# Statistics of the second layer's first norm taken inside the feed-forward part before it, and the qkv projection's VectorE program written out straight

## The chip, the cores and the metric

The kernel runs on one core of a Trainium2 chip. The metric is the device time of one execution in microseconds. The kernel before took 4527.44 us as the median of three runs (4523.49 to 4529.83). One execution was recorded by the profiler; it took 4526.61 us, with a span of 4524.6 us.

The engines are named as in the profile: PE (TensorE), DVE (VectorE), ACT (ScalarE), POOL (GpSimd) and SP (SyncE, which issues DMAs here).

## The reference, cut to what matters

The model has two layers on 6250 nodes of 256 features and 100000 edges: an attention over the edges and a feed-forward part in each. The end of the first layer and the start of the second are what the change touches.

```python
# layer 0, feed-forward: 3124 of the 6250 nodes (those with the largest weight) get a gated ffn
h = _layernorm(x)
weights = h @ wr + br
sel_idx = top_k(weights, 3125)[1][:3124]
y = (gelu(h[sel_idx] @ w1 + b1) @ w2 + b2) * weights[sel_idx][:, None]
x = x + (zeros_like(h).at[sel_idx].set(y) + h)

# layer 1, attention: a norm over the 256 features of each node, then four projections
h = _layernorm(x)                       # mean, variance, 1/sqrt(var + eps) of the new x
m = h @ W_n2m.T
q, k, v = m @ Wq.T + bq, m @ Wk.T + bk, m @ Wv.T + bv      # 128 wide each
x_r = m @ Wskip.T + bskip
beta = sigmoid(concat([out, x_r, out - x_r]) @ Wbeta.T)    # out: the attention's sums
```

The part of beta's logit that depends on `x_r` alone is a dot product of 128 numbers per node, the skip logit.

## The kernel before, in words

The nodes stand in SBUF as `g.x`, 128 partitions by 50 blocks of 256 floats; 50 blocks are also the unit of all that follows. Three stages lie behind each other: `first_ffn`, `message_weights`, `project`.

**First ffn.** It goes through ten turns of five blocks each. For every block PE computes the hidden layer (L1579) and the `down` product (L1589) into one of two PSUM tiles `f_py`. DVE reads it with a bias added (`output`, L1386) and, since a node's gate is known only after the choice of the 3124, multiplies by the gate and adds to `g.x` later (`gate_output`, L1392). The outputs of turns 0 to 3 are held until the gates are known; 20 of these early outputs are gated then, five at once and one behind each output of turns 4 to 6.

Beside this, DVE sorts the edges (`EdgeSort`), and the order of both is written out by hand. In turns 4, 5 and 6 (`merge_phase`) the order on PE is: the hidden products, eight transposes of sorting data (L451), three `down` blocks, eight more transposes, two `down` blocks. DVE copies the first transposes (L443), does sorting steps (L400, L401) with two outputs between them, offers the sorted data for the second transposes (L438 is the wait that PE then sits in), finishes the third output, copies again, and goes on with the other two. PE may begin a `down` only when DVE has read the output before the last, since there are two tiles `f_py` (L1387 is DVE's signal).

In turns 7 and 8 DVE counts edges for a lookup (L521), three counts ahead of each output, and places the indices (L536 to L538): two batches of ten after turn 7, three after turn 8. POOL gathers with them, 50 indirect DMAs (L546) that begin in each batch when it is placed. In turn 9 DVE finishes five outputs and compares the gathered rows (L555, L557) batch by batch, and L561 ends the stage's work on DVE; SP then shifts the result in three DMAs (L568 to L570).

**Message weights.** SP loads the second layer's weights, PE transposes them (the last at L1813), DVE copies them (L1825), and PE multiplies them together. DVE's program in this stage begins with `Stats.vector`: 50 bn_stats over `g.x` (L198), seven operations on 128 x 50, a square root on ACT, a reciprocal; only then come the copies.

**Projection.** `project` goes block by block: DVE normalises (L265), PE transposes twice (L297), ACT copies (L323), PE multiplies 256 by 512 (L307), and DVE finishes with `rows4` (L2142 to L2147): bias to `x_r`, bias to q, k and v, a product with the skip weights and its sum over 128, q scaled twice (once for `spread`, once for the table). SP stores two tables, and POOL scatters q beside it (L740). Each engine's program is a loop over groups of ten blocks; on DVE and PE the last ten stand straight behind a loop of four iterations. In DVE's loop, addresses by block number are worked out in registers.

Of the kernel before, what the change touches and what calls it, by code (L numbers as in the profile page):

```python
# [8 lines left out]
ALU = mybir.AluOpType  # L9
ACT = mybir.ActivationFunctionType  # L10
AX = mybir.AxisListType
# [4 lines left out]
P = 128  # L16
N = 6250
D = 256
NB = 50
# [7 lines left out]
PU = 10  # L27
# [3 lines left out]
EPS = 1e-5  # L31


class Links:
# [5 lines left out]
    def __init__(self, eng, sem):  # L40
        self.eng, self.sem, self.n, self.turns = eng, sem, 0, 0
# [136 lines left out]
class Stats:  # L178


    def __init__(self, g, s):
        self.g = g
        self.six = s.sb("six", [P, NB * 6])
        self.t = s.sb("t", [P, 3, NB])
        self.dve, self.var_ready, self.std_ready = s.sem("sdve"), s.sem("var_ready"), s.sem("std_ready")

    def vector(self, v):
        g, t, six = self.g, self.t, self.six
        v6 = six[:].rearrange("p (b k) -> p k b", k=6)
        ln = Links(v, self.dve)  # L190
        if g.x_loaded is not None:
            v.wait_ge(g.x_loaded, 16)
            g.x_loaded = None
        with v.Fori(0, NB // PU) as i:
            ln.enter(i, PU)
            for u in range(PU):
                b = i * PU + u
                ln.mark(v.bn_stats(six[:, bass.ds(b * 6, 6)], flat(g.x, D)[:, bass.ds(b * D, D)]))  # L198
            ln.leave(NB // PU)
        ln.settle()  # L200
        ln.mark(v.tensor_tensor(g.mean[:], v6[:, 1, :], v6[:, 4, :], ALU.add))
        ln.mark(v.tensor_tensor(t[:, 0, :], v6[:, 1, :], v6[:, 4, :], ALU.subtract))
        ln.link(v.tensor_tensor(t[:, 1, :], v6[:, 2, :], v6[:, 5, :], ALU.add))
        ln.mark(v.tensor_scalar(g.mean[:], g.mean[:], 0.5, None, ALU.mult))
        ln.mark(v.tensor_scalar(t[:, 1, :], t[:, 1, :], 1.0 / D, EPS, ALU.mult, ALU.add))
        ln.link(v.tensor_tensor(t[:, 0, :], t[:, 0, :], t[:, 0, :], ALU.mult))
        v.scalar_tensor_tensor(out=t[:, 2, :], in0=t[:, 0, :], scalar=0.25, in1=t[:, 1, :],
                               op0=ALU.mult, op1=ALU.add).then_inc(self.var_ready, 1)
        v.wait_ge(self.std_ready, 1)
        ln.link(v.reciprocal(g.rstd[:], t[:, 2, :]))  # L210

    def scalar(self, act):
        act.wait_ge(self.var_ready, 1)
        act.activation(self.t[:, 2, :], self.t[:, 2, :], ACT.Sqrt).then_inc(self.std_ready, 1)


def node_stats(nc, g, name):
# [10 lines left out]


def project(nc, g, name, w, width, out_width, finish, per, tables=(), prepare=None, depth=2,  # L230
            beside=None, ready=None):

# [3 lines left out]
    turns = NB // PU  # L238
    with Stage(nc, name) as s:
        xn = [s.sb(f"xn{k}", [P, D]) for k in range(RING)]  # L240
        out = [s.sb(f"out{k}", [P, max(out_width, 1)]) for k in range(RING)]
# [5 lines left out]
        normed, turned, copied, product, finished, dve = (s.sem(x) for x in (  # L247
            "normed", "turned", "copied", "product", "finished", "dve"))
        stored = s.sems("stored", RING)
        with s.block() as block:  # L250
# [3 lines left out]
            @block.vector  # L254
            def _(v):
                ln = Links(v, dve)
                v.sem_inc(finished, RING)

                def norm(i, u):
                    b = i * PU + u  # L260
                    v.wait_ge(finished, i * PU + (u + 1))
                    if prepare is not None:
                        prepare(v, b, xn[u % RING]).then_inc(normed, 1)
                        return
                    v.tensor_scalar(xn[u % RING][:], rows(b), g.mean[:, bass.ds(b, 1)], g.rstd[:, bass.ds(b, 1)],  # L265
                                    ALU.subtract, ALU.mult).then_inc(normed, 1)

                def blocks(i, final=False):
                    for u in range(PU):
                        if u + 2 < PU or not final:  # L270
                            norm(i, u + 2)
                        v.wait_ge(product, i * PU + (u + 3))
                        if tables:
                            v.wait_ge(stored[u % RING], (i * (PU // RING) + (u // RING + 1)) * (16 * len(tables)))
                        if ready is not None:
                            ready(v, i, u)
                        b = i * PU + u
                        finish(v, ln, u % 2, b, rows(b), xn[u % RING], po[u % 2], out[u % RING]).then_inc(finished, 1)

                norm(0, 0)  # L280
                norm(0, 1)
                with v.Fori(0, turns - 1) as i:
                    ln.enter(i, PU * per)
                    blocks(i)
                    ln.leave(turns - 1)
                blocks(turns - 1, final=True)
                v.wait_ge(finished, NB + RING)

# [935 lines left out]
def first_ffn(nc, g, s, w1, b1, w2, b2, got, kept, sort, beside):  # L1224
# [7 lines left out]
    turns = NB // SUPER  # L1232
# [25 lines left out]
    lookup = Lookup(nc, g, s, sort, room, xnt[:].rearrange("p a k n -> p (a k n)")[:, 0:NB * P])  # L1258
# [32 lines left out]
    with s.block() as block:  # L1291
# [23 lines left out]
        def _(v):  # L1315
# [73 lines left out]
            def gate_output(i, j):  # L1389
                n = i * SUPER + j  # L1390
                v.wait_ge(doubled, n + 1)
                ln.mark(v.scalar_tensor_tensor(out=g.x[:, n, :], in0=place_of(n), scalar=gates[:, n:n + 1],  # L1392
                                               in1=g.x[:, n, :], op0=ALU.mult, op1=ALU.add))

            def finish_output(i, j):
                output(i, j)
                gate_output(i, j)
                if i < KNOWN + 3:
                    gate_early(1)

# [149 lines left out]
            for j in range(SUPER):  # L1550
                finish_output(9, j)
                if j >= 2:
                    lookup.compare(v, ln, j - 2)
            for k in (3, 4):
                lookup.compare(v, ln, k)
            lookup.finish(v, ln)
            ln.settle()

# [204 lines left out]
MSG = 128  # L1763
# [6 lines left out]
def message_weights(nc, g, w, bias, wedge, wback, wout, wskip):  # L1770
# [3 lines left out]
    with Stage(nc, "mw") as s:  # L1774
# [8 lines left out]
        pa, pb, pc, pd, pe_ = s.ps("pa"), s.ps("pb"), s.ps("pc"), s.ps("pd"), s.ps("pe")  # L1783
        pf = s.ps("pf")
        got, turned, copied, made, dve = (s.sem(x) for x in ("got", "turned", "copied", "made", "dve"))
        stats = Stats(g, s)
        I = g.ins
        with s.block() as block:
            @block.scalar
# [330 lines left out]
def l1_gnn(nc, g):  # L2120

    W = MSG + 2 * HEADS
    scale = float(1.0 / np.sqrt(np.float32(OUTC)))
    qtable = nc.dram_tensor("qtable", (NP, MSG), F32, kind="Internal").ap()
    kvtable = nc.dram_tensor("kvtable", (NP, 2 * MSG), F32, kind="Internal").ap()
    sums = g.msg_sums
    xr, wback, wout, wskip = g.room[:].rearrange("p (b m) -> p b m", m=MSG), g.wback, g.wout, g.wskip
    with Stage(nc, "g1") as s:
        last = s.sb("last", [P, W])
        wedge = s.sb("wedge", [RAD, P])  # L2130
        qlane = s.sb("qlane", [P, MSG])
        with Stage(nc, "g1p") as s1:
            w = s1.sb("w", [P, 2, 4 * MSG])
            bias = s1.sb("bias", [P, 4 * MSG])
            message_weights(nc, g, w, bias, wedge, wback, wout, wskip)

            q = s1.sb("q", [P, NB, MSG])
            junk = [s1.sb(f"junk{k}", [P, MSG]) for k in range(2)]

            def rows4(v, ln, h, b, rows, xn, po, out):  # L2140
                x_r = g.room[:, bass.ds(b * MSG, MSG)]
                ln.mark(v.tensor_tensor(x_r, po[:, 3 * MSG:], bias[:, 3 * MSG:], ALU.add))  # L2142
                ln.link(v.tensor_tensor(out[:], po[:, 0:3 * MSG], bias[:, 0:3 * MSG], ALU.add))
                ln.link(v.tensor_tensor(junk[h][:], x_r, wskip[:], ALU.mult))
                ln.mark(v.tensor_reduce(g.skip[:, bass.ds(b, 1)], junk[h][:], AX.X, ALU.add))
                ln.mark(v.tensor_scalar(flat(q, MSG)[:, bass.ds(b * MSG, MSG)], out[:, 0:MSG], scale, None, ALU.mult))
                return v.tensor_scalar(out[:, 0:MSG], out[:, 0:MSG], scale, None, ALU.mult)  # L2147

            spread = Spread(nc, g, "qs", MSG, MSG, g.dstf, C, g.start, g.end, g.qfirst, zeroed=True)
            with spread.s:  # L2150
                project(nc, g, "qkv", w, 4 * MSG, 3 * MSG, rows4, 5, [(qtable, 0, MSG), (kvtable, MSG, 3 * MSG)],
                        beside=lambda pool, finished: spread.scatter(pool, finished, q))
                spread.fetch(qtable, qlane)
        with Stage(nc, "g1e") as s1:
            keep = s1.sb("keep", [P, C])
            reset = s1.sb("reset", [P, C])
            boundaries(nc, g, "bnd1", g.dstf, C, reset, keep)
            attend_edges(nc, g, s1, wedge, keep, reset, qlane, g.qfirst, kvtable, sums, last)
        carry_in(nc, g, "car1", g.dstf, C, last, MSG, HEADS, sums)
# [1104 lines left out]
```

## Time and profile before

| | before |
|---|---|
| runs, median (lowest to highest) | 4527.44 us (4523.49 to 4529.83) |
| profiled execution: its own time, span | 4526.61 us, 4524.6 us |
| PE busy | 2543.2 us (56%) |
| DVE busy | 3305.9 us (73%) |
| ACT busy | 1896.7 us (42%) |
| POOL busy | 2832.1 us (63%) |

Busy time is a sum over the whole span, in which stages with different limits follow each other. The stages of this text lie between about 1550 and 1930 us: the ffn's turns 4 to 9 until 1780, the weights until 1812, the projection after that. In the tables of the trace, "idle before" is the time that an engine stood still ahead of a row, and the arrow names what ended it; DVEq, PEq are the sequencers of these engines, which is where a signal without arithmetic comes from.

### The profile page before, as it was taken

Reading aid. Unit: us, or ns where it says so; the run is one execution under the profiler, and the core shown is the slowest. Engines: PE = TensorE matmul, PEld = TensorE weight load, DVE = VectorE, ACT = ScalarE, POOL = GpSimd, SP = SyncE. Lnnn points to the kernel's source line nnn. Section 1 sums busy time; section 2 is a strip of 40 time slices with the busy share of each in tenths; the row PEclk is TensorE's granted clock in tenths of the full one; section 3 lists DMA queues with packets and bytes.
Section 4 is the critical chain, followed back from the end, with each engine's and each line's share of the span. In section 5 each row is a group of like instructions: output and inputs, shape, how many; then the busy total and the mean of one; then the engine's idle time right before and its main releaser. Section 6 shows DMA issues by size and latency. Waiting matters only on the chain. (4 is left out here: it accounts for less than half of the span.)

```text
span 4524.6 us, 47678 instructions
## 1 busy us (share of the span) xinstructions
PE 2543.2 (56%) x9616; PEld 1841.0 (41%) x9616; DVE 3305.9 (73%) x9688; ACT 1896.7 (42%) x6036; POOL 2832.1 (63%) x2820
## 2 busy tenths in 40 slices
PE   0522221121118995955555555534689999999924
PEld 0311111111116774334444444423456676776613
DVE  8658788887766785869888888986456666666647
ACT  2134444444426432147777777763422232322203
POOL 3567777777742004467777777743467777777752
PEclk9965555555559998955555555555689999999967
DMA  3268888888855701356666666643022222222226
GB/s 99 70 223 316 302 315 298 313 303 313 307 189 200 324 10 39 108 191 211 216 215 224 222 221 222 220 145 100 11 60 62 58 64 54 63 58 63 63 86 231
DMA packets 246042, 767.64 MB, mean 170 GB/s; under 512 B 69090, under 2 KB 133980, under 8 KB 216092
## 3 DMA queue, kind: packets, MB, share of 16 engines
q1 hardware_dynamic: 121244, 518.93, 30.1%
q0 software_dynamic: 115632, 237.42, 19.2%
q10 hardware_dynamic: 8912, 8.79, 0.6%
q14 instruction: 202, 1.65, 0.1%
q8 instruction: 52, 0.85, 0.1%
HBM read 479.47 MB, written 285.46 MB: 169 GB/s over the span
## 5 line engine op out<-in xcount | busy, mean ns | idle before, releaser
L1917 POOL DMA_INDIRECT g1e_kv<-kvtable,g_src x782 | 829.0, 1060 | 242.9 <-issue 235.5
L2229 POOL DMA_INDIRECT x1l_ge<-rtable,x1e_src x832 | 803.0, 965 | 269.4 <-issue 252.0
L1013 POOL DMA_INDIRECT g0e_zg<-ztable,g_src x782 | 790.6, 1011 | 243.8 <-issue 237.6
L1989 ACT ACTIVATE g1e_kv<-g1e_kv 128x32 f32<-128x32 f32 x3128 | 690.0, 315 | 0.0
L1943 PE MATMUL g1e_pe<-g_wedge,g1e_eat 64*128 64x128 f32 x1564 | 414.9, 439 | 451.1 <-DVE g1e_kv L2026 429.0
L1943 PEld LDWEIGHTS g1e_pe<-g_wedge,g1e_eat 64*128 64x128 f32 x1564 | 350.3, 324 | 535.5 <-issue 526.9
L1122 PE MATMUL g0e_pt<-g0e_dg,g0e_xn 128*128 128x128 f32 x200 | 60.3, 457 | 752.3 <-ACT g0e_dg L1151 722.5
L1102 DVE SCALAR_TENSOR_TENSOR g0e_ob<-g0e_ob,g0e_wd,g0e_zg 128x256 f32<-128x256 f32 x782 | 381.7, 488 | 42.3 <-ACT g0e_zg L1182 15.8
L2457 PE MATMUL x1l_py<-x1e_w,l_room 128*128 128x256 f32 x1600 | 386.3, 385 | 28.3 <-DVE x1l_yb L2296 28.3
L1122 PEld LDWEIGHTS g0e_pt<-g0e_dg,g0e_xn 128*128 128x128 f32 x200 | 47.0, 323 | 779.9 <-ACT g0e_dg L1151 748.9
L2457 PEld LDWEIGHTS x1l_py<-x1e_w,l_room 128*128 128x128 f32 x1600 | 304.4, 193 | 113.9 <-DVE x1l_yb L2296 41.1
L2447 PE MATMUL x1l_ph<-x1l_xt,x1e_w 128*128 128x320 f32 x1280 | 349.4, 432 | 0.0
L1182 ACT ACTIVATE g0e_zg<-g0e_zg,g0e_wd 128x256 f32<-128x256 f32 x782 | 316.9, 495 | 1.5
L2026 DVE TENSOR_TENSOR g1e_kv<-g1e_kv,g1e_pe 128x1024 f32<-128x1024 f32 (+1 forms) x230 | 227.4, 1054 | 120.2 <-DMA g1e_kv<-kvtable,g_src 119.8
L2466 PE MATMUL x1l_pt<-x1l_tbl,x1l_hot 128*128 128x400 f32 x768 | 294.5, 509 | 14.0 <-DVEq L2319 13.6
L2447 PEld LDWEIGHTS x1l_ph<-x1l_xt,x1e_w 128*128 128x128 f32 x1280 | 243.2, 190 | 105.3
L1071 DVE CUSTOM_DVE_ANT_0 g0e_ea<-g0e_ea,g0e_wew 128x256 f32<-128x256 f32 x782 | 274.8, 416 | 7.7 <-DMA g0e_ea<-in_edge_attr 7.7
L2531 ACT ACTIVATE l_room<-x1l_ph,x1e_b 128x320 f32<-128x320 f32 x320 | 168.0, 527 | 255.7 <-PE x1l_ph L2447 255.7
L2015 DVE SCALAR_TENSOR_TENSOR g1e_qd<-g1e_qd,g1e_keep 128x128 f32<-128x128 f32 x781 | 268.2, 343 | 1.4 <-DVE g1e_ob L2073 0.2
L2073 DVE SCALAR_TENSOR_TENSOR g1e_ob<-g1e_ob,g1e_keep,g1e_kv 128x132 f32<-128x132 f32 x736 | 255.6, 347 | 2.5 <-ACT g1e_kv L1989 0.8
L1960 ACT ACTIVATE g1e_eat<-g1e_pt 64x512 f32<-64x512 f32 (+1 forms) x230 | 119.4, 520 | 279.6 <-PE g1e_pt L1931 279.6
L546 POOL DMA_INDIRECT f_xnt<-keys,f_lk_gi x50 | 49.7, 995 | 293.9 <-DVE f_lk_gi L538 279.3
(480 smaller groups left out, 5377.4 us busy)
## 6 DMA issues: line engine op xcount, KB each, us to landing
gat_sums<-g0e_ob SPq DMA_DIRECT2D x46, 2193.0 KB, 8.4
g0e_ea<-in_edge_attr SPq DMA_DIRECT2D x46, 2176.0 KB, 14.5
msg_sums<-g1e_ob SPq DMA_DIRECT2D x46, 1156.0 KB, 4.5
qfirst<-f_zero SPq DMA_DIRECT2D x46, 1088.0 KB, 27.6
g1e_qd<-qfirst SPq DMA_DIRECT2D x46, 1088.0 KB, 5.4
expert_outputs<-x1l_yb SPq DMA_DIRECT2D x40, 640.0 KB, 3.0
g1e_ea<-in_edge_attr SPq DMA_DIRECT2D x46, 544.0 KB
x1g_y<-expert_outputs SPq DMA_DIRECT2D x9, 2560.0 KB, 14.0
```

What stands on the lines that cost most here:

```text
L1013: pool.indirect_dma_start(zg[h][:, k, :], None, ztable, bass.IndirectOffsetOnAxis(ap=g.src[:, col:col + 1], axis=0)).then_inc(z_got[h], 16)
L1071: ins = v.tensor_tensor_reduce(ea[h][:, k, :], ea[h][:, k, :], wew[:], 1.0, 0.0, ALU.mult, ALU.add, ew[:, k:k + 1])
L1102: ins = v.scalar_tensor_tensor(out=ob[h][:, k, 0:D], in0=before[:, 0:D], scalar=wd[h][:, 0, k:k + 1], in1=zg[h][:, k, 0:D], op0=ALU.mult, ...
L1182: act.activation(zg[h][:, k, 0:D], zg[h][:, k, 0:D], ACT.Copy, scale=wd[h][:, 1, k:k + 1]).then_inc(scaled[h], 1)
L1917: pool.indirect_dma_start(kv[t % KV][:, k, 0:2 * MSG], None, kvtable, bass.IndirectOffsetOnAxis(ap=g.src[:, col:col + 1], axis=0)).then_in ...
L1943: ins = pe.matmul(pe_[gi][:, z * P:(z + 1) * P], eat[n % 2][:, z * P:(z + 1) * P], wedge[:], start=True, stop=True)
L1989: ins = act.activation(vv, vv, ACT.Copy, scale=kv[t % KV][:, k, 2 * MSG + a:2 * MSG + a + 1])
L2015: return v.scalar_tensor_tensor(out=qd[t % 2][:, k, :], in0=before, scalar=keep[:, col:col + 1], in1=qd[t % 2][:, k, :], op0=ALU.mult, op1 ...
L2229: pool.indirect_dma_start(ge[k][:, c, :], None, table, bass.IndirectOffsetOnAxis(ap=src[:, col:col + 1], axis=0)).then_inc(got[k], 16)
L2447: ins = pe.matmul(ph[u % 4][:, 0:hw], w1[:, k, ch * P:(ch + 1) * P], xt[:, k, z * hw:(z + 1) * hw], start=(k == 0), stop=(k == 1))
L2457: ins = pe.matmul(py[n % 2][:, 0:D], ht[q % 2][:, c, j * P:(j + 1) * P], w2[:, q * HC + c, :], start=(c == 0), stop=(c == HC - 1))
L2466: ins = pe.matmul(pt[c % 2][:, 0:BLKS * F], hot[c // HALF][:, k, c % HALF * P:(c % HALF + 1) * P], tbl[:, k, :], start=(k == 0), stop=(k = ...
```

## The change

Three things change. First, `gate_output` notes each gated block, and `moments` takes up to two bn_stats of noted blocks behind each output, leaving the newest one for the next time; `close_moments`, ahead of the last compare, does what is left and the seven operations on 128 x 50. Their results lie in tiles that the choice no longer needs (`f_over`, `f_keys`), and mean and variance go to `g.mean` and `g.rstd`. Second, in the weight stage `Stats(given=True)` does only the square root and the reciprocal, ahead of the copies. Third, DVE's four iterations of ten blocks in the projection become forty written blocks (`straight`), and product and sum of the skip logit become one call, whose sum goes to `g.skip[:, b:b + 1]`. PE, ACT and SP keep their loops there.

```diff
 class Stats:
     def vector(self, v):
+        if self.given:
+            v.sem_inc(self.var_ready, 1)
+            v.wait_ge(self.std_ready, 1)
+            ln = Links(v, self.dve)
+            ln.link(v.reciprocal(self.g.rstd[:], self.g.rstd[:]))
+            return
...
-                with v.Fori(0, turns - 1) as i:
-                    ln.enter(i, PU * per)
-                    blocks(i)
-                    ln.leave(turns - 1)
+                if straight:
+                    for i in range(turns - 1):
+                        blocks(i)
+                else:
...
+            def moments(left):
+
+                for n, count in due[:max(len(due) - left, 0)][:2]:
+                    ln.settle(count)
+                    ln.mark(v.bn_stats(all6[:, n * 6:(n + 1) * 6], g.x[:, n, :]))
+                    due.remove((n, count))
...
             def finish_output(i, j):
                 output(i, j)
                 gate_output(i, j)
+                moments(1)
                 if i < KNOWN + 3:
                     gate_early(1)
...
-            for k in (3, 4):
-                lookup.compare(v, ln, k)
+            lookup.compare(v, ln, 3)
+            close_moments()
+            lookup.compare(v, ln, 4)
...
-        stats = Stats(g, s)
+        stats = Stats(g, s, given=True)
...
-                ln.link(v.tensor_tensor(junk[h][:], x_r, wskip[:], ALU.mult))
-                ln.mark(v.tensor_reduce(g.skip[:, bass.ds(b, 1)], junk[h][:], AX.X, ALU.add))
+                ln.mark(v.tensor_tensor_reduce(junk[h][:], x_r, wskip[:], 1.0, 0.0, ALU.mult, ALU.add, g.skip[:, b:b + 1]))
```

DVE's order in turn 4, first output, before and after. `so_sort` is the sorting data, `f_py` PE's product, `f_gates` the gates.

```order
L400 TENSOR_TENSOR so_sort<-so_sort 128x64x8
L401 TENSOR_TENSOR so_sort<-so_sort 128x64x8
L1386 TENSOR_TENSOR f_xnt<-f_py,f_b 128x256
L1392 SCALAR_TENSOR_TENSOR g_x<-f_xnt,f_gates,g_x 128x256 x2
L400 TENSOR_TENSOR so_sort<-so_sort 128x128x4
```

```order
L412 TENSOR_TENSOR so_sort<-so_sort 128x64x8
L413 TENSOR_TENSOR so_sort<-so_sort 128x64x8
L1398 TENSOR_TENSOR f_xnt<-f_py,f_b 128x256
L1404 SCALAR_TENSOR_TENSOR g_x<-f_xnt,f_gates,g_x 128x256
L1415 BN_STATS f_over<-g_x 128x6 x2
L1404 SCALAR_TENSOR_TENSOR g_x<-f_xnt,f_gates,g_x 128x256
L412 TENSOR_TENSOR so_sort<-so_sort 128x128x4
```

Two bn_stats stand between the output's own gating and that of an early output, ahead of the next sorting step; so it is behind all 15 outputs of turns 4 to 6.

The end of turn 8 on DVE, where the last output is followed by the placing (`f_lk_gi` are the indices that POOL gathers with):

```order
L1386 TENSOR_TENSOR f_xnt<-f_py,f_b 128x256
L1392 SCALAR_TENSOR_TENSOR g_x<-f_xnt,f_gates,g_x 128x256
L536 TENSOR_SCALAR f_lk_c<-f_lk_c 128x4
L537 TENSOR_SCALAR f_lk_c<-f_lk_c 128x10
L538 CAST f_lk_gi<-f_lk_c 128x10
```

```order
L1398 TENSOR_TENSOR f_xnt<-f_py,f_b 128x256
L1404 SCALAR_TENSOR_TENSOR g_x<-f_xnt,f_gates,g_x 128x256
L1415 BN_STATS f_over<-g_x 128x6
L548 TENSOR_SCALAR f_lk_c<-f_lk_c 128x4
L549 TENSOR_SCALAR f_lk_c<-f_lk_c 128x10
L550 CAST f_lk_gi<-f_lk_c 128x10
```

One bn_stats stands between the gating and the placing; the other outputs of turn 8 have one each as well, ahead of the next three counts.

A block of the projection's loop on DVE, before and after (ISA and REGISTER_ALU rows have no work on data, but for the ISA rows with tiles: these are the call that multiplies and sums, and its second part):

```order
L265 TENSOR_SCALAR qkv_xn<-g_x,g_mean,g_rstd 128x256
L2142 ISA
L2142 TENSOR_TENSOR l_room<-qkv_po,g1p_bias 128x128
L2143 TENSOR_TENSOR qkv_out<-qkv_po,g1p_bias 128x384
L48 REGISTER_ALU
L2144 TENSOR_TENSOR g1p_junk<-l_room,l_wskip 128x128
L48 REGISTER_ALU
L2145 ISA
L2145 TENSOR_REDUCE l_skip<-g1p_junk 128x1
L2146 REGISTER_ALU
L2146 TENSOR_SCALAR g1p_q<-qkv_out 128x128
L2147 TENSOR_SCALAR qkv_out<-qkv_out 128x128
```

```order
L273 TENSOR_SCALAR qkv_xn<-g_x,g_mean,g_rstd 128x256
L2181 TENSOR_TENSOR l_room<-qkv_po,g1p_bias 128x128
L2182 TENSOR_TENSOR qkv_out<-qkv_po,g1p_bias 128x384
L2183 ISA g1p_junk,l_skip<-l_room,l_wskip 128x128
L2183 ISA l_skip 128x1
L2184 TENSOR_SCALAR g1p_q<-qkv_out 128x128
L2185 TENSOR_SCALAR qkv_out<-qkv_out 128x128
```

The order of the data operations is the same, without the register rows between them; the sum's second part stands directly behind the call.

## Rows read from the trace of the kernel before

**Rows 1.** Windows: start:end us, span, busy of PE, PEld, DVE, ACT, POOL, clock, DMA, GB/s.

```profile
1556.00:1697.00 141.00, 136.33 (x587) 107.84 (x586) 117.72 (x201) 40.62 (x74) 0.00 (x0) 0.99 0.03 11
1646.20:1649.60 3.40, 3.40 (x10) 2.68 (x9) 3.33 (x6) 0.00 (x0) 0.00 (x0) 0.50 0.03 5
```

**Rows 2.** Timeline of PE, ffn: start, us, line, operation, count [idle before <-releaser].

```profile
1568.58 1.09 PE L451 MATMUL f_trip<-g_ident,so_sort 128*128 128x128 f32 x8 [0.53 <-DVEq L438]
...
1606.02 1.09 PE L451 MATMUL f_trip<-g_ident,so_sort 128*128 128x128 f32 x8 [0.97 <-DVEq L438]
1606.94 7.07 PE L1589 MATMUL f_py<-f_w,f_ht 128*128 128x256 f32 x32
...
1644.78 1.09 PE L451 MATMUL f_trip<-g_ident,so_sort 128*128 128x128 f32 x8 [2.30 <-DVEq L438]
1645.71 8.76 PE L1589 MATMUL f_py<-f_w,f_ht 128*128 128x256 f32 x32
...
1688.19 3.69 PE L1589 MATMUL f_py<-f_w,f_ht 128*128 128x256 f32 x16 [0.87 <-DVEq L1387]
```

**Rows 3.** Timeline of DVE, ffn turns 5 to 9.

```profile
1594.72 1.22 DVE L443 COPY so_sort<-f_trip 128x1024 f32<-128x1024 f32 x1 [6.12 <-PE f_trip L451]
...
1712.60 0.42 DVE L1386 TENSOR_TENSOR f_xnt<-f_py,f_b 128x256 f32<-128x256 f32 x1 [10.06 <-PE f_py L1589]
...
1774.06 1.49 DVE L555 TENSOR_TENSOR f_xnt<-f_xnt,g_nodeid 128x1280 f32<-128x1280 f32 x1 [8.43 <-DMA f_xnt<-keys,f_lk_gi]
```

**Rows 4.** Timeline of POOL, the gathers.

```profile
1732.89 0.94 POOL L546 DMA_INDIRECT f_xnt<-keys,f_lk_gi  x1 [8.86 <-DVE f_lk_gi L538]
```

**Rows 5.** Groups by line, DVE, weight stage: operation, count | busy us, mean ns | idle before.

```profile
L198 DVE BATCH_NORM_STATS2 mw_six<-g_x x50 | 16.4, 409 | 6.3 <-PEq L105 6.3
```

**Rows 6.** Timeline of DVE, dot products over 256 elements in the ffn.

```profile
1464.25 0.42 DVE L1356 CUSTOM_DVE_ANT_0 f_room<-g_x,f_wr 128x256 f32<-128x256 f32 x1
1464.59 0.08 DVE L1356 DVE_READ_ACCUMULATOR2_ANT f_dots<- 128x1 f32 x1
1464.59 0.42 DVE L1356 CUSTOM_DVE_ANT_0 f_room<-g_x,f_wr 128x256 f32<-128x256 f32 x1
```

**Rows 7.** Timeline of PE and DVE, weight stage.

```profile
1793.89 0.63 PE L1813 MATMUL mw_pc<-g_ident,mw_m2n 128*128 128x128 f32 x2
...
1802.11 0.69 DVE L1825 COPY mw_fourt<-mw_pa 128x512 f32<-128x512 f32 x1
```

**Rows 8.** Timeline of DVE, projection.

```profile
1816.34 0.29 DVE L2142 TENSOR_TENSOR l_room<-qkv_po,g1p_bias 128x128 f32 x1 [4.68 <-PE qkv_po L307]
...
1838.87 0.41 DVE L265 TENSOR_SCALAR qkv_xn<-g_x,g_mean,g_rstd 128x256 f32 x1 [0.44 <-DVE qkv_out L2147]
...
1909.59 0.29 DVE L2142 TENSOR_TENSOR l_room<-qkv_po,g1p_bias 128x128 f32<-128x128 f32 x1 [0.35 <-PE qkv_po L307]
...
1910.38 0.29 DVE L2144 TENSOR_TENSOR g1p_junk<-l_room,l_wskip 128x128 f32<-128x128 f32 x1
...
1910.90 0.22 DVE L2146 TENSOR_SCALAR g1p_q<-qkv_out 128x128 f32<-128x128 f32 x1
...
1911.52 0.29 DVE L2142 TENSOR_TENSOR l_room<-qkv_po,g1p_bias 128x128 f32<-128x128 f32 x1
...
1926.13 0.29 DVE L2142 TENSOR_TENSOR l_room<-qkv_po,g1p_bias 128x128 f32<-128x128 f32 x1 [0.20 <-PE qkv_po L307]
```

**Rows 9.** Timeline of PE, first layer's projection (z) at a loop's end, then qkv.

```profile
206.22 0.44 PE L297 MATMUL z_pt<-g_ident,z_xn 128*128 128x128 f32 x2
...
1830.19 1.88 PE L307 MATMUL qkv_po<-g1p_w,qkv_xt 128*128 128x512 f32 x4
...
1832.18 1.88 PE L307 MATMUL qkv_po<-g1p_w,qkv_xt 128*128 128x512 f32 x4
...
1839.34 0.44 PE L297 MATMUL qkv_pt<-g_ident,qkv_xn 128*128 128x128 f32 x2 [0.82 <-DVE qkv_xn L265]
...
1922.34 3.75 PE L307 MATMUL qkv_po<-g1p_w,qkv_xt 128*128 128x512 f32 x8
```

More of the change, by code:

```diff
@@ L178, with __init__ @@
 class Stats:
[L181 to L184, printed above, removed]
+    def __init__(self, g, s, given=False):
+        self.g, self.given = g, given
+        if not given:
+            self.six = s.sb("six", [P, NB * 6])
+            self.t = s.sb("t", [P, 3, NB])
         self.dve, self.var_ready, self.std_ready = s.sem("sdve"), s.sem("var_ready"), s.sem("std_ready")
     def vector(self, v):
+        if self.given:
[4 more added lines that the diff above has]
+            return
         g, t, six = self.g, self.t, self.six
@@ L213, in scalar @@
         act.wait_ge(self.var_ready, 1)
-        act.activation(self.t[:, 2, :], self.t[:, 2, :], ACT.Sqrt).then_inc(self.std_ready, 1)
+        var = self.g.rstd[:] if self.given else self.t[:, 2, :]
+        act.activation(var, var, ACT.Sqrt).then_inc(self.std_ready, 1)
 def node_stats(nc, g, name):
@@ L230, in project @@
 def project(nc, g, name, w, width, out_width, finish, per, tables=(), prepare=None, depth=2,
-            beside=None, ready=None):
+            beside=None, ready=None, straight=False):
     turns = NB // PU
@@ L281, in _ @@
                 norm(0, 1)
-                with v.Fori(0, turns - 1) as i:
-                    ln.enter(i, PU * per)
-                    blocks(i)
-                    ln.leave(turns - 1)
+                if straight:
+                    for i in range(turns - 1):
+                        blocks(i)
+                else:
+                    with v.Fori(0, turns - 1) as i:
+                        ln.enter(i, PU * per)
+                        blocks(i)
+                        ln.leave(turns - 1)
                 blocks(turns - 1, final=True)
@@ L1393, in gate_output, with close_moments @@
                                                in1=g.x[:, n, :], op0=ALU.mult, op1=ALU.add))
+                due.append((n, ln.n))
+            due = []
+            all6 = over[:].rearrange("p a b -> p (a b)")[:, 0:NB * 6]
+            def moments(left):
[3 more added lines that the diff above has]
+                    due.remove((n, count))
+            def close_moments():
+                while due:
+                    moments(0)
+                ln.settle()
+                k6 = all6.rearrange("p (b k) -> p k b", k=6)
+                ln.mark(v.tensor_tensor(keys[:, 0, :], k6[:, 1, :], k6[:, 4, :], ALU.subtract))
+                ln.mark(v.tensor_tensor(keys[:, 1, :], k6[:, 2, :], k6[:, 5, :], ALU.add))
+                ln.link(v.tensor_tensor(keys[:, 2, :], k6[:, 1, :], k6[:, 4, :], ALU.add))
+                ln.mark(v.tensor_tensor(keys[:, 0, :], keys[:, 0, :], keys[:, 0, :], ALU.mult))
+                ln.mark(v.tensor_scalar(keys[:, 1, :], keys[:, 1, :], 1.0 / D, EPS, ALU.mult, ALU.add))
+                ln.link(v.tensor_scalar(g.mean[:], keys[:, 2, :], 0.5, None, ALU.mult))
+                ln.mark(v.scalar_tensor_tensor(out=g.rstd[:], in0=keys[:, 0, :], scalar=0.25, in1=keys[:, 1, :],
+                                               op0=ALU.mult, op1=ALU.add))
             def finish_output(i, j):
@@ L2150, in l1_gnn @@
             with spread.s:
-                project(nc, g, "qkv", w, 4 * MSG, 3 * MSG, rows4, 5, [(qtable, 0, MSG), (kvtable, MSG, 3 * MSG)],
-                        beside=lambda pool, finished: spread.scatter(pool, finished, q))
+                project(nc, g, "qkv", w, 4 * MSG, 3 * MSG, rows4, None, [(qtable, 0, MSG), (kvtable, MSG, 3 * MSG)],
+                        beside=lambda pool, finished: spread.scatter(pool, finished, q), straight=True)
                 spread.fetch(qtable, qlane)
```

## The prediction

> **What bounds the kernel now.** The page comes first: no engine is busy over the whole span, so a gain has to be read stretch by stretch, in the three that the diff touches. I read them in the order of the program: busy time by stage, PE's timeline, DVE's, POOL's, then the weight stage, then the projection.
>
> The first ffn, turns 4 to 9. From 1556 to 1697 us PE is busy 136.3 of 141 us and DVE 117.7 [rows 1]: PE is the bound and DVE has 23 us over. But PE's few gaps are DVE's doing. Before the second transposes of turns 4, 5 and 6 PE sits 0.53, 0.97 and 2.30 us for DVE's offer, and before the last `down` of turn 7 0.87 us for DVE to have read an output [rows 2]. In the other direction DVE waits 6.12 us for the transposes that open the next turn, 10.06 us for the first output of turn 8, and 8.43 us for the last gathers [rows 3]. POOL then sets the end: its second batch of gathers starts when DVE has placed it, after 8.86 us of idling [rows 4], and the last compare waits for that batch. So the chain is: PE through turn 7, DVE from turn 8's first output (1712.60) to the placing that starts POOL at 1732.89 [rows 3, 4], POOL to the end.
>
> The weight stage. DVE takes 50 bn_stats first, 16.4 us [rows 5], and comes to the copy at L1825 only at 1802.11, although PE's transposes, which that copy reads, ended at 1793.89 + 0.63 = 1794.52 [rows 7]. DVE is the bound there.
>
> The projection. L2142 opens DVE's part of a block: 1816.34 to 1926.13 are 49 intervals in 109.79 us, 2.24 each [rows 8]. In the last ten blocks, which are straight already, DVE goes from 1909.59 to 1911.52, 1.93 us, when it waits for nothing [rows 8]. PE goes from one block's matmuls to the next in 1.99 us where it waits for nothing (1830.19 to 1832.18), and at a turn of the loops it waits 0.82 us for DVE's normalised rows [rows 9]. Looped DVE blocks are longer than 1.93, so DVE sets the pace and PE is close behind.
>
> **The change, part by part.**
> *Statistics into the ffn.* 50 bn_stats are added. Fifty in a row keep DVE busy for 16.4 us though one lasts 0.409, so they overlap and one costs DVE (16.4 - 0.4)/49 = 0.33 us [rows 5]. The waits they carry are for outputs gated at least one output earlier, so they are met. Which lie on the chain?
> - Turns 4 to 6: each output takes two (one for itself, one for an early gate). Two outputs stand ahead of the offer, so four bn_stats, 1.32 us, come on top of each of PE's three gaps: 12 on the chain. The other three outputs of a turn lie behind the offer; their six make DVE later by 2.0, in all 3.3 us, against 6.12 less about 1.0 for the transposes themselves: covered.
> - Turn 7: the output that PE waits for has two outputs before it, four bn_stats: 16. The five behind it end before turn 8's first output, for which DVE waits 10.06.
> - Turn 8: one behind each of five outputs, DVE back to back, the placing behind them: 21.
> - Turn 9: five, then one more and seven operations on 128x50, at most 8 x 0.41 = 3.3 us, within the 8.43 of waiting for gathers: free.
> So 21 x 0.33 = +6.9 us. POOL's first batch moves by 12 + 9 = 21 as well, so its 8.86 us of slack stays. If all 21 cost their full 0.41: +8.6. If DVE's idle time hid all but the five of turn 8: +1.7. I take 6.9: the waits that would hide more stand on the other side of PE.
>
> *PE's clock.* The gaps become 1.85, 2.29, 3.62 and 2.19 us. After the present gap of 2.30 the granted clock was 0.50, the lower of the two levels, from 1646.2 to 1649.6 [rows 1], and the same 32 matmuls took 8.76 us instead of 7.07 [rows 2]; after 0.53, 0.87 and 0.97 it stayed up. Of the three gaps that grow to about 2, I count on one such fall more: +1.7 us, between 0 and 3 x 1.69 = 5.1. The Trainium skill ("TensorE: Matmul & The Clock Gate", HAM oscillation) says that idle gaps make the clock fall and that the price is paid at every fall; the trace agrees, with 1.69 us for one. [...]
>
> *Weight stage.* The bn_stats and seven small operations go; the square root and the reciprocal stay, but come at the stage's start, while PE still waits for weights. DVE then copies when PE is done, at 1794.6 instead of 1802.11: -7.5 us, less than half of the 16.4 that DVE sheds there. Late next are the weight DMAs that release PE. A lower bound is the same -7.5 with nothing more; should PE's matmuls, now closer behind its transposes, run at the upper clock, perhaps 1 more.
>
> *Projection.* The loop's jump on DVE goes (an idle of 0.44 at L265 each time [rows 8]), with it the register instructions, and a multiply and a reduction become one call. It is two instructions still: the main one and a read of the accumulator. No row has it at 128 elements. At 256 the next one starts 0.34 us later [rows 6]; today's two take 1910.38 to 1910.90, 0.52 [rows 8]. From above 0.34, from below half of it, 0.17: DVE's block falls from 1.93 to between 1.58 and 1.75, and I take 1.65, the middle; even 1.75 is 0.24 below PE's 1.99. So PE becomes the bound: 47 x 1.99 and twice 3.75/2 = 1.88 for the last two blocks, which have no transposes to share PE with [rows 9], 97.3 us, against 109.79: -12.5. PE's own loop keeps its four jumps. Their cost lies between nothing and the 0.82 that is DVE's today; in the first projection, whose DVE also loops, PE passes the end of an iteration with no idle at all (206.22, [rows 9]), so I take 0.05 each: -12.3 in all, between -9.2 and -13.4 (a pace of 1.97). POOL's scatter (0.98 us) and SP's two stores are well under 1.99 a block.
>
> Sum: 6.9 + 1.7 - 7.5 - 12.3 = -11.2. The profiled execution took 4526.61 us (span 4524.6 and 2.0 around it): 4515.4. The runs' median is 4527.44, 0.8 above: **4516** us. The bounds together give 1.7 + 0 - 8.5 - 13.4 = -20.2 and 8.6 + 5.1 - 7.5 - 9.2 = -3.0.
>
> **Rivals.**
> - *Every gap drops the clock and PE's jumps cost.* For it: 2.19 and 2.29 are next to 2.30. Against: 1.85 is untried, and 206.22 shows no jump. With half of 0.82 a jump the projection gains 10.8, and 6.9 + 5.1 - 7.5 - 10.8 = -6.3: 4521, no change that can be told.
> - *The fused call saves nothing and PE does not take over.* Blocks go as the last ten do now, (1926.13 - 1909.59)/8 = 2.07 each [rows 8]: 49 x 2.07 = 101.4, -8.4; the sum is -7.3: 4520. For it: these ten are straight already. Against: their long intervals begin with PE waiting for DVE, and DVE gets shorter.
> - *The moments hide.* +1.7 and no fall: -18: 4509. Against: rows 2, where PE already waits for DVE.
> - *Slower: DVE's straight program starves for code.* Forty blocks of seven instructions come where ten were looped. If every block waited once as at a jump now, 0.44 [rows 8], DVE would be at 2.1 and nothing turns; it decides from a stall of 0.6 us a block (1.65 + 0.6 = 2.25, where the projection no longer pays the 1.1 that ffn and weight stage cost together), and at 1.0 a block the projection takes 49 x 2.65 = 130 us, +20, the sum +21: 4548. Against: the ffn's code on DVE is straight, and so are the last ten blocks; neither shows an idle that ends in nothing.
> The Trainium skill ("Runtime: NRT & Kernel Launch", Instruction fetch mechanics) has code streamed ahead in sequence, mostly hidden, and a taken branch as what breaks it. The idle at the jump agrees (0.44 us, L265), and straight blocks show none; by it the slow rival falls away and PE's four jumps keep a price, up to 4 x 0.82 in place of 0.2: 4519.
>
> **How the numbers follow.** Under 0.2% (9 us) this kernel's measurement can't be told from no change: the three runs lie 6 us apart. Forecast with nought to two falls: 0.58. All falls and jumps: 0.22. No take-over by PE: 0.11. Moments hidden: 0.05. Slower: 0.04. The forecast lies on the faster side of 4518.4 nine times in ten, the hidden case always, the two cases of small gain once in ten: 0.52 + 0.05 + 0.03 = 0.60 faster; 0.36 the same; 0.04 slower. The range takes in the bounds but for the slow case and the outermost tip of the hidden one: 4508 to 4524; the forecast alone 4511 to 4520.
>
> **What would show it.** Right: 50 new bn_stats of 0.41 us; PE idle before the second transposes near 1.9, 2.3 and 3.6 us, before turn 7's last `down` near 2.2; the clock at 0.50 behind some of these; POOL's second batch about 7 to 9 us later, still idling near 9 before it; in the weight stage the copy directly behind PE's transposes; in the projection 1.97 to 1.99 us a block, DVE waiting for PE in every block and PE for nobody. Wrong: PE's gaps unchanged (the moments are free), DVE without waits in the projection (PE did not take over), DVE idle there with no releaser (code), or an end of the ffn that moved with something other than POOL's second batch.

## The result, and the profile after

The changed kernel took 4508.03 us as the median of five runs (4507.19 to 4518.14); the kernel before, beside it, 4529.83 (4523.49 to 4535.34). The ratio is 0.9957 (95% interval 0.9947 to 0.9968), 14 to 24 us less. In a second comparison, beside other kernels, it was 0.9977 (0.9964 to 0.9989), 5 to 16 us less. It is faster, by more than the forecast's 11 us in the first and by about that in the second.

The two profiled executions, 4526.61 and 4514.83 us, differ by 11.8, but that agrees with the forecast by chance. I cut each execution at four events: PE's first hidden product of turn 4, SP's first shift DMA, DVE's first bias of the projection, DVE's first memset of the edge stage.

| us | ffn, turns 4 to 9 | weights | projection | sum | all the rest |
|---|---|---|---|---|---|
| before | 238.16 | 38.94 | 123.12 | 400.22 | 4126.4 |
| after | 241.62 | 31.37 | 109.65 | 382.64 | 4132.2 |
| difference | +3.46 | -7.57 | -13.47 | -17.58 | +5.8 |

The three stretches lose 17.6 us; the rest, where the code is the same, was 5.8 longer in this one execution. That is its usual spread: in four later executions of nearly the same kernel (e9 and e10 below) it took between 4121.6 and 4132.1. So the sum has to be checked stretch by stretch.

The timeline of PE in the changed kernel, turns 4 to 7, answers [rows 2] (columns as there):

```profile
1571.40 1.09 PE L463 MATMUL f_trip<-g_ident,so_sort 128*128 128x128 f32 x8 [1.25 <-DVEq L450]
...
1609.56 1.09 PE L463 MATMUL f_trip<-g_ident,so_sort 128*128 128x128 f32 x8 [1.69 <-DVEq L450]
...
1649.04 1.09 PE L463 MATMUL f_trip<-g_ident,so_sort 128*128 128x128 f32 x8 [3.02 <-DVEq L450]
...
1649.97 7.07 PE L1628 MATMUL f_py<-f_w,f_ht 128*128 128x256 f32 x32
...
1687.30 3.69 PE L1628 MATMUL f_py<-f_w,f_ht 128*128 128x256 f32 x16 [0.51 <-DVEq L1399]
...
1692.51 3.69 PE L1628 MATMUL f_py<-f_w,f_ht 128*128 128x256 f32 x16 [1.53 <-DVEq L1399]
```

The three gaps before the transposes grew by 0.72 us each, not by 1.32, and the clock stayed up behind the longest, where it had fallen before: 7.07 us for the 32 matmuls in place of 8.76. DVE's timeline around the first of these gaps shows why 0.72:

```profile
1564.63 0.42 DVE L1398 TENSOR_TENSOR f_xnt<-f_py,f_b 128x256 f32<-128x256 f32 x1
1565.20 0.48 DVE L1404 SCALAR_TENSOR_TENSOR g_x<-f_xnt,f_gates,g_x 128x256 f32<-128x256 f32 x1
1565.61 0.74 DVE L1415 BATCH_NORM_STATS2 f_over<-g_x 128x6 f32<-128x256 f32 x2
1566.27 0.47 DVE L1404 SCALAR_TENSOR_TENSOR g_x<-f_xnt,f_gates,g_x 128x256 f32<-128x256 f32 x1
1566.65 0.68 DVE L412 TENSOR_TENSOR so_sort<-so_sort 128x512 f32<-128x512 f32 x1
...
1570.63 0.42 DVE L1398 TENSOR_TENSOR f_xnt<-f_py,f_b 128x256 f32<-128x256 f32 x1
1571.20 0.48 DVE L1404 SCALAR_TENSOR_TENSOR g_x<-f_xnt,f_gates,g_x 128x256 f32<-128x256 f32 x1
1571.61 0.74 DVE L1415 BATCH_NORM_STATS2 f_over<-g_x 128x6 f32<-128x256 f32 x2
1572.27 0.47 DVE L1404 SCALAR_TENSOR_TENSOR g_x<-f_xnt,f_gates,g_x 128x256 f32<-128x256 f32 x1
```

PE's transposes begin at 1571.40. In DVE's order the offer that releases them stands behind the last of these rows; in time it comes before the second output's bn_stats (1571.61) have begun. A bn_stats itself costs what was forecast: two of them lengthen the first output's part by 0.66 (1565.61 to 1566.27).

On POOL the second group of gathers answers [rows 4], on DVE the copy of the weight stage [rows 7] and blocks of the projection [rows 8]:

```profile
1738.85 0.95 POOL L558 DMA_INDIRECT f_xnt<-keys,f_lk_gi  x1 [8.80 <-DVE f_lk_gi L550]
```

```profile
1779.60 1.49 DVE L567 TENSOR_TENSOR f_xnt<-f_xnt,g_nodeid 128x1280 f32<-128x1280 f32 x1 [6.61 <-DMA f_xnt<-keys,f_lk_gi]
...
1800.46 0.69 DVE L1864 COPY mw_fourt<-mw_pa 128x512 f32<-128x512 f32 x1 [9.56 <-PE mw_pc L1852]
...
1903.20 0.29 DVE L2181 TENSOR_TENSOR l_room<-qkv_po,g1p_bias 128x128 f32<-128x128 f32 x1 [0.26 <-PE qkv_po L319]
1903.41 0.55 DVE L2182 TENSOR_TENSOR qkv_out<-qkv_po,g1p_bias 128x384 f32<-128x384 f32 x1
1903.99 0.29 DVE L2183 CUSTOM_DVE_ANT_0 g1p_junk<-l_room,l_wskip 128x128 f32<-128x128 f32 x1
1904.21 0.08 DVE L2183 DVE_READ_ACCUMULATOR2_ANT l_skip<- 128x1 f32 x1
1904.21 0.23 DVE L2184 TENSOR_SCALAR g1p_q<-qkv_out 128x128 f32<-128x128 f32 x1
1904.35 0.22 DVE L2185 TENSOR_SCALAR qkv_out<-qkv_out 128x128 f32<-128x128 f32 x1
1904.48 0.41 DVE L273 TENSOR_SCALAR qkv_xn<-g_x,g_mean,g_rstd 128x256 f32<-128x256 f32 x1
1905.19 0.29 DVE L2181 TENSOR_TENSOR l_room<-qkv_po,g1p_bias 128x128 f32<-128x128 f32 x1 [0.30 <-PE qkv_po L319]
```

The copy now waits for PE's transposes. In the projection DVE waits for PE in every block; the 49 intervals take 96.54 us, 1.970 each, and the call with its sum takes 0.22 us of DVE (1903.99 to 1904.21) where two operations took 0.52. PE's timeline in the same stretch has no idle; from one block's matmuls to the next's it takes 1.99 and 1.94 us in turn here, and 1.97 each in the middle of the stretch:

```profile
1824.50 1.88 PE L319 MATMUL qkv_po<-g1p_w,qkv_xt 128*128 128x512 f32 x4
1826.22 0.44 PE L309 MATMUL qkv_pt<-g_ident,qkv_xn 128*128 128x128 f32 x2
1826.49 1.88 PE L319 MATMUL qkv_po<-g1p_w,qkv_xt 128*128 128x512 f32 x4
1828.21 0.39 PE L309 MATMUL qkv_pt<-g_ident,qkv_xn 128*128 128x128 f32 x2
1828.43 1.88 PE L319 MATMUL qkv_po<-g1p_w,qkv_xt 128*128 128x512 f32 x4
```

### The profile page after: what moved, and what is told of

Same layout as the page of the kernel before. It is cut to its first block and busy times, and to the rows that moved or that the text cites. A ratio compares the mean times of both kernels' runs of the same rounds, so it can differ in the third digit from the quotient of the medians.

```text
span 4513.0 us, 47275 instructions
## 1 busy us (share of the span) xinstructions
PE 2535.8 (56%) x9616; PEld 1837.0 (41%) x9616; DVE 3292.1 (73%) x9688; ACT 1897.3 (42%) x6036; POOL 2841.6 (63%) x2820
## 5 line engine op out<-in xcount | busy, mean ns | idle before, releaser
L2504 PE MATMUL x1l_pt<-x1l_tbl,x1l_hot 128*128 128x400 f32 x768 | 296.0, 511 | 13.7 <-DVEq L2357 13.2
```

The costliest lines, as they stand in the source:

```text
L2504: ins = pe.matmul(pt[c % 2][:, 0:BLKS * F], hot[c // HALF][:, k, c % HALF * P:(c % HALF + 1) * P], tbl[:, k, :], start=(k == 0), stop=(k = ...
```

## The experiments

The stretches of all of them, in us (the ffn's turns 4 to 7 apart), each from one profiled execution, e9 and e10 from two:

| | turns 4 to 7 | ffn | weights | projection | sum |
|---|---|---|---|---|---|
| before | 152.48 | 238.16 | 38.94 | 123.12 | 400.22 |
| after | 154.72 | 241.62 | 31.37 | 109.65 | 382.64 |
| r1_after_again | 154.73 | 241.68 | 31.17 | 109.86 | 382.71 |
| e1_ffn_only | 154.73 | 241.81 | 31.45 | 123.06 | 396.32 |
| e2_proj_only | 152.53 | 238.13 | 38.61 | 109.79 | 386.53 |
| e3_straight_unfused | 154.72 | 241.81 | 31.16 | 117.29 | 390.26 |
| e4_no_skip | 157.20 | 244.12 | 30.91 | 107.67 | 382.70 |
| e5_settle_offer | 163.96 | 250.88 | 31.57 | 110.17 | 392.62 |
| e6_moved | 152.72 | 238.07 | 31.41 | 110.07 | 379.55 |
| e8_best | 148.29 | 226.34 | 31.17 | 109.43 | 366.94 |
| e9_gap6_short (a, b) | 154.04, 154.05 | 241.36, 241.39 | 31.35, 31.42 | 109.93, 109.92 | 382.64, 382.73 |
| e10_gap6_long (a, b) | 154.62, 154.65 | 243.50, 243.56 | 30.97, 30.97 | 109.47, 109.43 | 383.94, 383.96 |

**The changed kernel again** (no edit).

> The changed kernel once more, beside the other three of this set. Theory, the stretch from turn 4 to the edge stage is the same in every execution but for falls of PE's clock: 382.6 us, or 1.7 to 2.4 more with a fall behind the gap of 3.02 us; what differs between executions lies ahead of it and behind it. Rival, the stretch itself varies as the whole time does, by 5 us and more.

382.71 in place of 382.64, while the whole was 62 us longer (4570.43 as the median, beside 4580.27 for the kernel before). The theory holds: the stretches repeat, the rest varies. The interval of this comparison begins at 0.9964; the stretches' 17.6 us alone would give 0.9962, which lies inside the first interval and just outside this one.

**The parts apart.** e1 takes back the projection, e2 takes back ffn and weight stage.

```diff
# e1_ffn_only
-                project(..., rows4, None, ..., straight=True)
+                project(..., rows4, 5, ...)
# and multiply and reduce apart, as before
# e2_proj_only
-                moments(1)
...
-            close_moments()
...
-        stats = Stats(g, s, given=True)
+        stats = Stats(g, s)
```

> The moments in the ffn and the short weight stage of the change, with the projection as it was before (looped, multiply and reduce apart). I read three stretches: ffn (PE's first hidden product of turn 4 to SP's first shift DMA: 238.16 us before, 241.62 in the changed kernel), weights (from there to DVE's first bias of the projection: 38.94 and 31.37), projection (from there to the first memset of the edge stage: 123.12 and 109.65). Theory, the parts add: 241.6, 31.4 and 123.1, so 4.1 us less than before, a ratio of 0.999; the ffn may differ by 1.7 for a fall of the clock more or less. Rival, the gain of the whole (19 us by the ratio, 11.6 by the two profiled executions) sits in part behind these stages: the stretches the same, but the time 8 us or more below before.

> The projection of the change alone, the ffn and the weight stage as before. Theory, the parts add: ffn 238.2, weights 38.9, projection 109.7, so 13.5 us less than before, a ratio of 0.997. Rival, the straight program gives or costs something in the stages behind it (it leaves less code to load): the stretches the same, the time more than 5 us away from that.

Each stretch is that of the kernel whose code it has, to 0.4 us: the parts add. By time e1 is 0.9994 (0.9985 to 1.0004) and e2 0.9978 (0.9965 to 0.9992); -3.9 and -13.7 us would be 0.9991 and 0.9970, inside both intervals. For a gain or loss behind the stretches, the rival, there is no sign, but intervals 9 and 12 us wide would not show a small one.

**What the single call gives.**

```diff
# e3_straight_unfused
-                ln.mark(v.tensor_tensor_reduce(junk[h][:], x_r, wskip[:], 1.0, 0.0, ALU.mult, ALU.add, g.skip[:, b:b + 1]))
+                ln.link(v.tensor_tensor(junk[h][:], x_r, wskip[:], ALU.mult))
+                ln.mark(v.tensor_reduce(g.skip[:, bass.ds(b, 1)], junk[h][:], AX.X, ALU.add))
# e4_no_skip: neither, but a memset of g.skip at b == 0
```

> The change without its single call for the skip logit: multiply and reduce apart, forty blocks straight. Theory: a DVE block of 1.93 us is too near to PE's 1.97 for PE to set the pace alone; the blocks go as the last ten of the kernel before, 2.07 us each, and the projection takes 49 x 2.07 + 13.3 = 114.8 us, 5.1 more than the changed kernel. Rival, the straight program alone makes PE the bound, and the single call gives nothing: 1.97 us a block, 109.7 us.

> The change without the skip logit at all (left out; its tile is cleared once). Theory, PE is the bound of the projection: 1.97 us a block and 109.7 us, as with the logit, DVE only waits 0.2 us longer in each block. Rival, the chain through DVE (normalise, transpose, copy, product, bias) still sets the pace: 0.2 us a block less, 1.76, and 99.6 us for the stretch.

Straight alone brings the projection from 123.12 to 117.29, 2.12 us a block, slower than the 2.07 taken from the last ten blocks of before, so 2.5 us above the 114.8 expected; the single call brings the other 7.6. DVE's timeline in e3 alternates:

```profile
1836.76 0.29 DVE L2181 TENSOR_TENSOR l_room<-qkv_po,g1p_bias 128x128 f32<-128x128 f32 x1 [0.24 <-PE qkv_po L319]
...
1838.77 0.29 DVE L2181 TENSOR_TENSOR l_room<-qkv_po,g1p_bias 128x128 f32<-128x128 f32 x1
...
1841.00 0.29 DVE L2181 TENSOR_TENSOR l_room<-qkv_po,g1p_bias 128x128 f32<-128x128 f32 x1 [0.24 <-PE qkv_po L319]
```

In every second block DVE shows no wait (2.01), and in the next it waits 0.24 (2.23). Of two engines this close neither sets a clean pace. In e4, which leaves the skip logit out, DVE loses another 0.22 us a block and waits 0.46 in each; the stretch loses 2.0 us, 0.04 a block, not the 0.2 of the rival. So PE is the bound of the changed projection, with a remnant of 0.04 that still hangs on DVE.

**When the offer leaves.**

```diff
                 finish_output(i, 1)
+                ln.settle()
                 sort.offer()
                 finish_output(i, 2)
```

> One wait added to the changed kernel: in turns 4 to 6 DVE waits for all its work ahead of the offer before it gives the signal. Theory, the signal leaves when DVE's sequencer comes to it, which is once the read of the second output has ended, with two gatings and two bn_stats still to run; with the wait it comes behind these, 1.5 us later: gaps of 2.75, 3.2 and 4.5 us in place of 1.25, 1.69 and 3.02, and the ffn 4.5 us longer (246.1, and 1.7 to 2.4 more for each fall of the clock). Rival, the signal has always come behind the work ahead of it, and two bn_stats cost 0.72 a gap for another reason: no gap moves.

Its PE timeline:

```profile
1574.39 1.97 PE L463 MATMUL f_trip<-g_ident,so_sort 128*128 128x128 f32 x8 [2.70 <-DVEq L450]
...
1615.48 1.97 PE L463 MATMUL f_trip<-g_ident,so_sort 128*128 128x128 f32 x8 [3.14 <-DVEq L450]
...
1657.84 1.97 PE L463 MATMUL f_trip<-g_ident,so_sort 128*128 128x128 f32 x8 [4.47 <-DVEq L450]
```

The gaps grew by 1.45 each, to what the theory said. The signal is an instruction with no wait of its own, and DVE gives it when it comes to it, while two gatings and two bn_stats that stand ahead of it have not ended. The clock fell behind all three (1.97 in place of 1.09 us for eight transposes): 9.2 us in all, 4.3 of gaps and 4.9 of clock. The falls made turns 4, 5 and 6 longer by 1.5, 1.4 and 2.4 us, and turn 7 gave 0.4 back.

**The bn_stats where DVE idles.**

```diff
 def finish_output(i, j):
-                moments(1)
+                if i < KNOWN + 3 and j or i == turns - 1:
+                    moments(1)
...
             lookup.place(v, ln, 1)
+            catch_up(len(due))
...
             for k in range(2, 5):
                 lookup.place(v, ln, k)
+            catch_up(len(due))
```

> The changed kernel with its bn_stats put where DVE idles: none behind the first outputs of turns 4 to 6 and in turns 7 and 8, what has gathered by then behind the placing at the end of turn 7 (16) and of turn 8 (5). Theory, the bn_stats ahead of the offer, in turn 7 and in turn 8 are all that the ffn lost: gaps of 0.53, 0.97, 2.30 and 0.87 again, ffn 236.5 us without a fall of the clock (238.2 with one as before), 5.1 less than the changed kernel, and weights and projection as there: 31.4 and 109.7. Rival, the bn_stats take time wherever they stand (they delay turn 8's first output or the last gathers): the ffn stays near 241.

The gaps were 0.60, 1.04, 2.37 and 0.88, and the ffn took 238.07 us, with the fall of the clock behind the third gap as in the kernel before (8.76 us for the 32 matmuls). So the 50 bn_stats cost nothing there that shows, but for 0.07 us that stays in each of the three gaps ahead of the transposes, and the 3.5 us of the changed ffn came from those ahead of PE's waits and in turn 8, less the fall of the clock that was missing there. By time it can't be told from the changed kernel: 0.9977 (0.9964 to 0.9990).

**What decides the fall.** e9 leaves out `moments(1)` at turn 6's first output, e10 at those of turns 4 and 5; what is left out is taken later.

> What decides whether PE's clock falls behind the third gap? The changed kernel without the two bn_stats behind the first output of turn 6 (they are taken later): gaps of 1.25, 1.69 and 2.30 us, the third as long as in the kernel before but 1.4 us later in the stage. Theory, its place decides (2.30 fell at its place in three executions of three, 3.02 ended later and fell in one of five): no fall, 32 matmuls behind it in 7.07 us, turns 4 to 7 in 154.0 us. Rival, the kind of gap decides (2.30 falls wherever it stands): 8.7 us, and 155.7 for the turns.

> The same kernel again, since one fall or none says little: the theory of the place forecasts 154.0 us for turns 4 to 7, its rival 155.7.

> The other way round: the changed kernel without the bn_stats behind the first outputs of turns 4 and 5 (taken later), so that the third gap is 3.02 us long and begins where that of the kernel before began. Theory of the place: the clock falls behind it, 8.7 us for the 32 matmuls and turns 4 to 7 in 155.0 us. Rival: a gap of 3.02 does as it did in four executions of five, no fall, 7.07 us and 153.3.

> The same kernel again: the theory of the place forecasts 155.0 us for turns 4 to 7, its rival 153.3.

The PE timeline of e9 (first execution) and of e10 (first execution):

```profile
1647.92 1.09 PE L463 MATMUL f_trip<-g_ident,so_sort 128*128 128x128 f32 x8 [2.37 <-DVEq L450]
1648.85 7.07 PE L1629 MATMUL f_py<-f_w,f_ht 128*128 128x256 f32 x32
```

```profile
1646.42 1.91 PE L463 MATMUL f_trip<-g_ident,so_sort 128*128 128x128 f32 x8 [3.02 <-DVEq L450]
1648.12 7.97 PE L1629 MATMUL f_py<-f_w,f_ht 128*128 128x256 f32 x32
```

And windows of the granted clock (its column is the third from the end) in e10 (first execution), over the transposes and first matmuls behind the gap, and in the changed kernel at the like place:

```profile
1646.50:1649.00 2.50, 2.50 (x11) 2.31 (x12) 2.35 (x8) 0.00 (x0) 0.00 (x0) 0.51 0.00 0
```

```profile
1650.40:1653.80 3.40, 3.40 (x17) 3.00 (x16) 3.22 (x7) 0.00 (x0) 0.00 (x0) 1.00 0.02 5
```

In four executions of four the fall went with the place and not with the length. At the place of the kernel before, the third gap cost a fall in five executions of five (before, e2, e6, e10 twice), whether 2.30 or 3.02 us long; 1.4 us later it cost a fall in only one of seven (after, r1, e1, e3, e9 twice without, e4 with), though in e9 it was as short as 2.37 and in the others 3.02. But the place alone does not settle it: up to this gap e4 has the same code as after, r1, e1 and e3, which had no fall. And since the gaps of turns 4 and 5 are what moved the place, it can't be told from their lengths. Why the outcome went with it stays open. The Trainium skill ("TensorE: Matmul & The Clock Gate", HAM oscillation) has idle gaps make the clock fall; e5 agrees with three falls in three gaps of 2.70 to 4.47 us, while the gap of 3.02 in the changed kernel passed without one in both executions, so here an idle gap of that size did not decide by itself.

**A version that beats both.** e6, and in DVE's order: ahead of the offer only the first output's read; two counts ahead of each output of turn 7, ten ahead of turn 8's first and one behind each; the third batch of gathers placed after turn 8's second output, the fourth after its fourth; two compares ahead of turn 9's outputs.

```diff
-                finish_output(i, 0)
+                output(i, 0)
                 for b in lanes[2:]:
                     sort.stage(2 ** b)
-                finish_output(i, 1)
                 sort.offer()
+                output(i, 1)
+                gate_output(i, 0)
+                gate_early(1)
...
+            counts_of(10)
             for j in range(SUPER):
-                for _ in range(3):
-                    next(work)
                 finish_output(8, j)
+                counts_of(1)
+                if j == 1:
+                    lookup.place(v, ln, 2)
+                if j == 3:
+                    lookup.place(v, ln, 3)
```

> The kernel above with DVE's order mended further: in turns 4 to 6 only the read of the first output stands ahead of the offer, in turns 7 and 8 the counts are spread so that DVE is not late (two ahead of each output of turn 7, ten ahead of turn 8's first), POOL's third, fourth and fifth batches are placed one by one during turn 8, and the first two compares stand ahead of turn 9's outputs. Theory, DVE's lateness is all that PE and POOL waited for: no gap on PE but up to 0.9 us in turn 6, POOL without an idle between its 50 gathers (50 x 1.25 = 62.5 us), ffn about 224 to 226 us, 16 to 18 less than the changed kernel; the whole 33 us below the kernel before, a ratio of 0.993. Rival, the gathers or the compares wait for something else (ACT's part of the counts, the outputs of turn 9): POOL idles again, and the ffn stays at 232 or more.

PE's and POOL's timelines of it:

```profile
1643.36 1.09 PE L463 MATMUL f_trip<-g_ident,so_sort 128*128 128x128 f32 x8 [0.89 <-DVEq L450]
...
1670.35 1.98 PE L522 MATMUL f_trip<-so_sort,g_ones 128*128 128x512 f32 x4 [1.76 <-DVE so_sort L516]
```

```profile
1721.90 0.94 POOL L558 DMA_INDIRECT f_xnt<-keys,f_lk_gi  x1 [0.30 <-issue]
1723.14 0.94 POOL L558 DMA_INDIRECT f_xnt<-keys,f_lk_gi  x1 [0.30 <-issue]
```

The last gather of the second batch and the first of the third follow each other in 1.24 us: the idle of 8.80 is gone. The ffn takes 226.34 us, the sum is 33.3 less than before, and by time the ratio is 0.9934 (0.9918 to 0.9950), faster than both. The ffn is 0.3 over the forecast: a gap of 1.76 us that I had not foreseen opened before turn 7's `down` products (L522), where DVE is late with the sorted data; no run shows which of its operations make it late.

## Why the prediction was right or wrong

- *Weight stage.* Forecast -7.5, measured -7.57, with the copy behind PE's transposes. Right.
- *Projection.* Forecast -12.3, measured -13.47, of which 13.25 lies in the 49 intervals. The take-over by PE happened. The pace was mis-sized: 1.970 us a block, the lower bound of the text, and not 1.99: that was one interval of [rows 9], and in the changed kernel intervals of 1.99 and 1.94 take turns at both ends of the stretch, around 1.97 in its middle. Without the single call the rival of no take-over would have come about: e3's 117.29 us lie near its 2.07 a block. The four jumps of PE cost nothing that shows: no row of PE in the 50 blocks has an idle. The Trainium skill ("Runtime: NRT & Kernel Launch", Instruction fetch mechanics) has a taken branch stall the fetch when its target is not in the code already loaded; PE's rows show no price for its jumps here. Of the straight program starving for code there is no sign either.
- *Statistics in the ffn.* The step "four bn_stats ... come on top of each of PE's three gaps: 12 on the chain" failed. It read the offer from the order of DVE's program, as if a signal came when the work ahead of it has ended. It comes when it is reached: in each of turns 4 to 6 two bn_stats of four stood ahead of it in time, so 6 on the chain and not 12 (3 x 0.72 = 2.2 us measured, 4.0 forecast). e5 shows the cause. The trace of the kernel before showed it already: PE's transposes of 1568.58 [rows 2] begin while the gatings of the second output, in DVE's timeline from 1568.45 to 1569.33, still run. I had not put the two timelines beside each other. DVE's rows:

```profile
1567.88 0.42 DVE L1386 TENSOR_TENSOR f_xnt<-f_py,f_b 128x256 f32<-128x256 f32 x1
1568.45 0.88 DVE L1392 SCALAR_TENSOR_TENSOR g_x<-f_xnt,f_gates,g_x 128x256 f32<-128x256 f32 x2
```

- Turn 7 was near the forecast in the sum of its waits for `down`, 0.51 + 1.53 = 2.04 in place of 0.87 (forecast 2.19), though the turn as a whole grew by 1.74, not 1.32. Turn 8 was right: from its hidden products to POOL's second group 42.81 us in place of 41.17, +1.64 = 5 x 0.33. But counted from turn 4's start that group came only 3.9 us later (197.53 for 193.65), where the text had 7 to 9, because of the two steps that failed. What of the bn_stats was called covered was: DVE waited 6.12 us for the next turn's transposes, now 3.54.
- *PE's clock.* The step "I count on one such fall more: +1.7" failed in sign. The fall of before went away, -1.7. It took the length of a gap for what decides; in e9 and e10 the fall went with the gap's place, and why is open.

The offers (1.8 us) and the clock (3.4) make up the 5.2 us by which the ffn was missed (8.6 forecast, 3.46 measured); with the pace of the projection the stretches came out 6.4 us better than the sum. That the profiled execution took 4514.83 us and the forecast was 4515.4 is the rest's 5.8 us, which hide the error.

## What to carry to other kernels

Here a signal without a wait left when DVE's sequencer reached it, not when the work that stood ahead of it had ended: read from the two engines' timelines side by side what runs at the moment it leaves, and count only the work that a wait ahead of the signal covers. Where an engine waits now and then for another, first move the other's reads and signals ahead of its bookkeeping; with the bn_stats where DVE idles and POOL's batches placed earlier, that gave nearly as much here (15.3 us of the ffn, e8 against the changed kernel) as the change itself (17.6). When the whole varies by more than the change, compare stretches between events of the program, which repeated to 0.7 us where the code was the same and no clock fell.

## What the runs showed of the hardware that I had not expected

- The clock's fall behind a gap of PE went with a shift of 1.4 us in its place (falls in five of five, then in one of seven), more than with a length between 2.30 and 3.02 us. A fall made its turn 1.4 to 1.7 us longer, and in two cases 2.4 (e5, turn 6) and 2.9 (e4, turn 6: 42.39 for 39.49).
- Two engines whose blocks differ by 0.04 us (DVE's 1.93 in the kernel before, PE's 1.97 in the changed kernel) fell in e3 into a pattern of two blocks (2.01 and 2.23) with a mean of 2.12, slower than either.
